# Query products over two pairs of tokens, reordered start, and a three-column maximum for the softmax reference

**Profile.** How to read it: one execution, slowest core, us unless ns; L and a number is a source line. 1 busy time by engine, 2 the same in 40 slices (tenths; PEclk the granted TensorE clock), 3 DMA queues, 4 the chain that set the end, 5 groups by cost and what they waited for, 6 DMA issues and landing times.

```text
span 2466.5 us, 39097 instructions; the slowest of 8 cores (2420.2 to 2466.5 us)
## 1 busy us (share of the span) xinstructions
PE 2314.8 (94%) x10449; PEld 1024.2 (42%) x10468; DVE 1695.7 (69%) x3522; ACT 1157.9 (47%) x2203; POOL 735.4 (30%) x726
## 2 busy tenths in 40 slices
PE   5789999999999999899999999999999799999997
PEld 2334444444444444334344444444444344444443
DVE  6347777777777775644455888888855767777774
ACT  5445555555555555544455333433344344444442
POOL 1333344343434333633343334444430000000000
PEclk9799999999999999978899999999999999999999
DMA  8728887888888888988888899999896634433332
GB/s 259 185 60 201 186 208 185 201 193 194 198 182 201 188 184 208 233 187 176 180 205 200 190 209 220 215 213 222 198 154 158 180 69 86 86 79 76 76 70 69
DMA packets 731927, 418.39 MB, mean 170 GB/s; under 512 B 651840, under 2 KB 651840, under 8 KB 727232
## 3 DMA queue, kind: packets, MB, share of 16 engines
q1 hardware_dynamic: 714048, 333.56, 62.9%
q0 software_dynamic: 15216, 71.85, 10.3%
q10 hardware_dynamic: 2448, 10.49, 1.0%
HBM read 201.86 MB, written 56.62 MB: 105 GB/s over the span
## 4 chain that ended last, share of the span: by engine, by line
PE 62%; DVE 15%; issue 7%; DMA 7%; ACT 5%; SPq 2%; POOL 1%; DVEq 1%; ACTq 0%; POOLq 0%
PE bank L570 28%; PE bank L555 26%; DMA pt<-pbuf 5%; PE bank L672 3%; PE bank L661 3%; DVE s L946 2%; DVE hh L1132 2%; PE bank L547 1%; ACT hq L1444 1%; SPq L1473 1%; DVE z L845 1%; DVE sc L1011 1%; DVE mh L861 1%; DVE sc L1025 1%; ACT pbuf L1288 1%
## 5 line engine op out<-in xcount | busy, mean ns | idle before, releaser
L570 PE MATMUL bank<-vr,pt 128*128 128x512 f16 x4096 | 985.0, 384 | 21.4 <-DMA pt<-pbuf 21.2
L570 PEld LDWEIGHTS bank<-vr,pt 128*128 128x128 f16 x4096 | 403.8, 99 | 520.8 <-issue 78.2
L555 PE MATMUL bank<-kb,qs 128*128 128x512 f16 x2048 | 538.5, 386 | 11.2 <-ACT bank L1342 9.6
L845 DVE SCALAR_TENSOR_TENSOR z<-z,al,bank 128x512 f32<-128x512 f32 x480 | 357.3, 745 | 256.9 <-PE bank L570 248.4
L1288 ACT ACTIVATE pbuf<-bank,nb,kcol 128x512 f16<-128x512 f32 x256 | 198.9, 777 | 673.5 <-DVE nb L866 659.8
L555 PE MATMUL bank<-tb,qs 128*128 128x512 f16 x1536 | 402.0, 385 | 38.4 <-DVE cm L1025 35.5
L402 POOL TENSOR_TENSOR tb<-kb 128x512 f16<-128x512 f16 x128 | 149.8, 1170 | 936.3 <-DMA kb<-vr 917.7
L555 PEld LDWEIGHTS bank<-kb,qs 128*128 128x128 f16 x2048 | 202.7, 99 | 263.3 <-issue 45.0
L555 PEld LDWEIGHTS bank<-tb,qs 128*128 128x128 f16 x1536 | 147.6, 99 | 239.5 <-issue 89.2
L661 PE MATMUL bank<-w1a,xqt 128*128 128x512 fp8e4 x896 | 218.2, 384 | 23.0 <-DMA xqt<-xqb 10.0
L1288 ACT ACTIVATE pbuf<-sc,nb,kcol 128x512 f16<-128x512 f32 x256 | 205.3, 802 | 0.0
(11 more groups left out here) (150 smaller groups left out, 2399.8 us busy)
## 6 DMA issues: line engine op xcount, KB each, us to landing
xb<-x_in SPq DMA_DIRECT2D x124, 512.0 KB, 5.6
xn_scr<-vr SPq DMA_DIRECT2D x128, 256.0 KB, 6.2
vr<-xn_scr SPq DMA_DIRECT2D x128, 256.0 KB, 4.1
wstream<-w1t POOLq DMA_DIRECT2D x32, 1024.0 KB, 7.1
wstream<-w2t POOLq DMA_DIRECT2D x32, 1024.0 KB, 7.4
w_scr<-wo SPq DMA_DIRECT2D x32, 256.0 KB, 4.5
z<-x_in SPq DMA_DIRECT2D x16, 512.0 KB, 5.1
y_out<-osb ACTq DMA_DIRECT2D x16, 512.0 KB, 5.3
```

What stands on the lines that cost most here:

```text
L555: mm = eng.matmul(out[:], qs[:, p, slot, i, :], src(i), start=(first and i == 0), stop=(i == 3), skip_group_check=True)
L570: mm = eng.matmul(ZB[b][:], pt[:, a, s % 2, kt, :], vt(kap, kt // 4)[:, half * 512:half * 512 + 512], start=(kt == 0), stop=(kt == 7))
L845: eng.scalar_tensor_tensor(out=dst, in0=dst, scalar=al[:, a, s % 2:s % 2 + 1], in1=ZB[b][:], op0=ALU.mult, op1=ALU.add).then_inc(d_z, 1)
```

**Old kernel.**

| what | before |
|---|---|
| time, median of 3 | 2450.37 us |
| the profiled execution: time / span of its slowest core (core 4) | 2468.08 / 2466.5 us |
| spans of the 8 cores | 2420.2 to 2466.5 us |
| granted TensorE clock, cores 0-3 / 4-7 (medians) | 0.987 / 0.979 |
| PE busy | 2314.8 us, 94% |
| DVE busy | 1695.7 us, 69% |
| ACT busy | 1157.9 us, 47% |
| POOL busy | 735.4 us, 30% |
| DMA | 418.39 MB, mean 170 GB/s |

**Reference program.**

```python
# x: (1, 16384, 1024) f32
x = x + layernorm(attn(layernorm(x)))
x = x + layernorm(ffn(layernorm(x)))

def attn(x):
    q, k, v = x @ Wq.T + bq, x @ Wk.T + bk, x @ Wv.T + bv
    return softmax(q @ k.T / 32) @ v

def bitlinear(x, W, b):          # ternary weights, 8-bit activations
    w_scale = max(mean(abs(W)), 1e-5)
    Wq = clip(round(W / w_scale), -1, 1) * w_scale
    x_scale = max(max(abs(x), axis=-1), 1e-5)
    xq = clip(round(x * (127 / x_scale)), -128, 127) * (x_scale / 127)
    return xq @ Wq.T + b

def ffn(x):
    return bitlinear(gelu(bitlinear(x, W1, b1)), W2, b2)
```

**Modification.**

- The query products of block `blk` take two pairs of tokens (steps 2 blk and 2 blk + 1) instead of all of one half of four steps. A block waits for its two steps alone, with eight semaphores for eight steps.
- The copy of a query bank is one instruction of 512 columns instead of two of 256.
- 28 query products stand before slot 0; the other four stand between strips of slot 0. The store of `q2` follows in slot 0.
- ScalarE evacuates pieces 0 to 10 of M, VectorE 11 to 15. VectorE takes the statistics of steps 0 to 3 ahead of its pieces; ScalarE's norms and VectorE's query sums have new places.
- The queue of SyncE transposes steps 0 to 3 before it stores them; the stores of later steps come two steps later.
- The two block maxima are written into columns gi and gi+1 of `mh`, and the reference is one maximum over three columns (two for the first group). `dd` is a `tensor_scalar` with the reference as its scalar, and the variance's addition of EPS is two instructions of one column.

```diff
+        ACT_PIECES, DVE_PIECES = list(range(11)), list(range(11, 16))
...
                     lo, hi = kcols(kap, 0), kcols(kap, 1)
-                    eng.wait_ge(s_k[kap % 4], 32 * (g + 1))
+                    eng.wait_ge(s_k[kap % 8], 32 * (g // 2 + 1))
                     eng.tensor_tensor(out=tt[:, 0, :, lo], in0=kk[:, 0:4, hi], in1=kk[:, 0:4, lo],
...
                 for i in range(7, 16):
-                    j = i - 7
-                    if j % 2 == 0:
-                        eng.wait_ge(a_mev, j // 2 + 1)
-                    else:
-                        eng.wait_ge(d_mev, j // 2 + 1)
+                    eng.wait_ge(a_mev, ACT_PIECES.index(i - 7) + 1)
                     product(i, range(8), True)
-                eng.wait_ge(a_mev, 8)
-                eng.wait_ge(d_mev, 8)
+                eng.wait_ge(a_mev, len(ACT_PIECES))
+                eng.wait_ge(d_mev, len(DVE_PIECES))
                 eng.wait_ge(d_kap, 2)
-                for n in range(32):
+
+                def queries(n):
+
                     blk, dc = divmod(n, 8)
-                    if n == 0:
-                        for i in range(4):
-                            eng.wait_ge(s_k[i], 32)
-                    if n == 16:
-                        for i in range(4):
-                            eng.wait_ge(s_k[i], 64)
+                    if dc == 0:
+                        eng.wait_ge(s_k[2 * blk], 32)
+                        eng.wait_ge(s_k[2 * blk + 1], 32)
                     if n >= 8:
                         eng.wait_ge(a_qev, n - 7)
-                    lo = (blk % 2) * 512
+                    lo = (blk % 2) * 256
                     for ec in range(8):
-                        mm = eng.matmul(bank[n % 8][:], m16[:, ec, dc * P:(dc + 1) * P],
-                                        kb[blk // 2][:, ec, lo:lo + 512],
+                        mm = eng.matmul(bank[n % 8].rearrange("p (u q) -> p u q", u=2),
+                                        m16[:, ec, dc * P:(dc + 1) * P],
+                                        kb[blk // 2][:, ec, :].rearrange(
+                                            "p (u q) -> p u q", u=2)[:, :, lo:lo + 256],
                                         start=(ec == 0), stop=(ec == 7))
...
+
+                for n in range(28):
+                    queries(n)
...
-                eng.wait_ge(a_qev, 32)
+                eng.wait_ge(a_qev, 27)
+                eng.wait_ge(d_qs, 4)
                 for s in range(NS):
...
                         for i in range(4):
-                            eng.wait_ge(s_k[i], 32 * (g + 1))
-                    if g % 16 == 0:
-                        eng.wait_ge(d_qs, 4 * (g // 16) + p + 1)
+                            eng.wait_ge(s_k[4 * (g % 2) + i], 32 * (g // 2 + 1))
+                    if g == 16:
+                        eng.wait_ge(d_qs, 4 + p + 1)
                     if s:
...
                     strip(A, p, 0, lambda i: kk[:, i, lo], True).then_inc(p_m1, 1)
+                    if s == 0:
+                        queries(28)
                     if s:
...
                     strip(D, p, 4, lambda i: tt[:, 0, i, :], True).then_inc(p_m5, 1)
+                    if s == 0:
+                        queries(29)
                     if s >= 2:
...
                     strip(B, p, 5, lambda i: tt[:, 1, i, :], False).then_inc(p_m6, 1)
+                    if s == 0:
+                        queries(30)
                     eng.wait_ge(a_t4, s + 1)
                     strip(D, p, 6, lambda i: kk[:, 4 + i, hi], False).then_inc(p_m3, 1)
+                    if s == 0:
+                        queries(31)
+                    if s == 1:
+                        eng.wait_ge(a_qev, 32)
                     if s:
...
                 eng.wait_ge(p_g, 1)
-                eng.tensor_scalar(out=kcol[:, 3:4], in0=bank[7][:, 8:9], scalar1=1.0 / 256.0,
+                eng.tensor_scalar(out=kcol[:, 2:3], in0=bank[7][:, 8:9], scalar1=1.0 / 8.0,
+                                  scalar2=32e-30, op0=ALU.mult, op1=ALU.max).then_inc(dve, c.up())
+                eng.tensor_scalar(out=kcol[:, 0:1], in0=bank[7][:, 8:9], scalar1=1.0 / 256.0,
                                   scalar2=1e-30, op0=ALU.mult, op1=ALU.max).then_inc(dve, c.up())
+                eng.wait_ge(dve, c.n - 1)
+                eng.reciprocal(out=kcol[:, 2:3], in_=kcol[:, 2:3]).then_inc(d_kap, 1)
                 eng.wait_ge(dve, c.n)
-                eng.tensor_single_scalar(out=kcol[:, 0:1], in_=kcol[:, 3:4], scalar=1.0,
+                eng.tensor_single_scalar(out=kcol[:, 1:2], in_=kcol[:, 0:1], scalar=-1.0,
                                          op=ALU.mult).then_inc(dve, c.up())
-                eng.tensor_single_scalar(out=kcol[:, 1:2], in_=kcol[:, 3:4], scalar=-1.0,
-                                         op=ALU.mult).then_inc(dve, c.up())
-                eng.reciprocal(out=kcol[:, 2:3], in_=kcol[:, 3:4]).then_inc(dve, c.up())
-                eng.wait_ge(dve, c.n)
-                eng.tensor_single_scalar(out=kcol[:, 2:3], in_=kcol[:, 2:3], scalar=1.0 / 32.0,
-                                         op=ALU.mult).then_inc(d_kap, 1)
                 eng.wait_ge(d_kap, 1)
...
                     eng.wait_ge(dve, c.n)
-                    eng.tensor_scalar_add(out=vv[:, q, 0, :], in0=mv[:, q, :, 1],
+                    eng.tensor_scalar_add(out=vv[:, q, 0, 0:1], in0=mv[:, q, 0, 1:2],
+                                          scalar1=EPS).then_inc(dve, c.up())
+                    eng.tensor_scalar_add(out=vv[:, q, 0, 1:2], in0=mv[:, q, 1, 1:2],
                                           scalar1=EPS).then_inc(d_var, 1)
...
-                def stats(kap):
+                def stats(kap, last):
                     eng.wait_ge(*x_here(kap))
+                    rows(kap, 0)
+                    if last is not None:
+                        nmr(last)
+                    rows(kap, 1)
                     if kap >= 2:
                         eng.wait_ge(a_norm, 2 * (kap - 1))
-                    rows(kap, 0)
-                    rows(kap, 1)
                     variance(kap)
...
-                evacuate(1)
-                evacuate(3)
-                evacuate(5)
-                stats(0)
-                evacuate(7)
-                nmr(0)
-                stats(1)
-                evacuate(9)
-                nmr(1)
-                stats(2)
+                stats(0, None)
+                stats(1, 0)
+                stats(2, 1)
+                stats(3, 2)
                 evacuate(11)
-                nmr(2)
-                stats(3)
-                evacuate(13)
                 nmr(3)
-                evacuate(15)
+                for i in DVE_PIECES[1:]:
+                    evacuate(i)
                 eng.tensor_tensor(out=bv2[32:33, :], in0=bvf[32:33, :], in1=bv2[32:33, :],
...
                 for kap in range(4, 8):
-                    stats(kap)
+                    stats(kap, None)
                     nmr(kap)
+                eng.wait_ge(a_qev, 8)
+                qsums(0)
+                qsums(2)
                 eng.wait_ge(a_qev, 16)
-                for p in range(4):
-                    qsums(p)
+                qsums(1)
+                qsums(3)
...
                     eng.wait_ge(dve, c.n)
-                    if gi == 0:
-                        eng.tensor_tensor(out=m, in0=cm[:, a, 0:1], in1=cm[:, a, 1:2],
-                                          op=ALU.max).then_inc(dve, c.up())
-                    else:
-                        eng.scalar_tensor_tensor(out=m, in0=cm[:, a, 0:1],
-                                                 scalar=mh[:, t, gi - 1:gi],
-                                                 in1=cm[:, a, 1:2], op0=ALU.max,
-                                                 op1=ALU.max).then_inc(dve, c.up())
+                    eng.reduce_max(out=m, in_=mh[:, t, max(0, gi - 1):gi + 2],
+                                   axis=AX).then_inc(dve, c.up())
                     eng.wait_ge(dve, c.n)
...
                     if gi:
-                        eng.tensor_tensor(out=dd[:, a, q:q + 1], in0=mh[:, t, gi - 1:gi], in1=m,
-                                          op=ALU.subtract).then_inc(d_dd, 1)
+                        eng.tensor_scalar(out=dd[:, a, q:q + 1], in0=mh[:, t, gi - 1:gi],
+                                          scalar1=m, scalar2=None,
+                                          op0=ALU.subtract).then_inc(d_dd, 1)
...
+
+                def block_max(s, a, blk):
+
+                    g, p = divmod(s, 4)
+                    return mh[:, (g // 16) * 8 + 2 * p + a, g % 16 + blk:g % 16 + blk + 1]
...
                                              op1=ALU.max,
-                                             accum_out=cm[:, 0, 1:2]).then_inc(d_c12, 1)
+                                             accum_out=block_max(s, 0, 1)).then_inc(d_c12, 1)
                     eng.wait_ge(d_c12, s + 1)
...
```

(93 more changed lines are left out.)

**Forecast.** The prediction took TensorE to bound the kernel where the change acts, its idle time being what could be won: 2450 - 31 (beginning) - 20 (slots) + 5 (transfers) = 2404 us, range 2384 to 2430 us.

**After the run.** New time over old: 0.968, so faster.

| | before | after |
|---|---|---|
| time, median | 2452.35 us (4 runs, 2443.43 to 2454.61) | 2373.99 us (4 runs, 2367.93 to 2375.73) |
| ratio | 1 | 0.968, 95% interval 0.965 to 0.971 |
| profiled execution, slowest core's span | 2466.5 us | 2366.4 us |
| spans of the 8 cores, mean | 2420.2 to 2466.5, 2437.2 us | 2352.2 to 2366.4, 2359.6 us |
| PE busy on core 4 | 2314.8 us, 94% | 2275.5 us, 96% |

What follows compares the result with a forecast made beforehand.

Steps and rivals of the forecast that it cites:

- the pair of gains that was forecast: TensorE's idle time won in two places: about 31 us at the beginning and 20 us in the slots.
- The beginning: From the end of the products for M through slot 0: shorter query waits, steadier clock, filled slot; about 31 us won.
- the first wait: Before the first query product: two transposes needed instead of four, so queries from about 58.5 us; 13.5 us won.
- the second 6.4 (7.7): Wait before the second half of the queries: later tokens have 13 us per block to arrive; 7.7 us won.
- the clock 5.0 (4): Both query stretches: 30 us against some 27 for steady matmuls, clock no longer falling in the gaps; 4 us won.
- Filling slot 0: Slot 0, 14.6 us long and half waiting, is filled by four query products; 6 us won.
- The slots: TensorE's 35.5 us of waits in 42 slots for VectorE's D-and-B maximum: 20 us won.
- Its reason, that operations with two tensor inputs are held: VectorE's small operations on mh: some held up by a microsecond; new forms reading one tensor each should not be.
- Given back to transfers: Transfers run close to full in the first half and may take back a few microseconds: 5 us.
- The way to the other side: Transposes 0 to 3 no earlier, slots waiting for kb and pt, lower clock: near 2465 us; chance of slower 0.02.

**Why the prediction was wrong: the gain in the slots was counted at 20 us, less 5 given back, and was 40 to 49 us.**

The main cause of the outcome is the pair of gains that was forecast, and the second is much larger than its term. Three small operations of VectorE on one or two elements per partition (the maximum that forms the new softmax reference, the difference dd of two references, and the addition of EPS to the variance) no longer stand still while GpSimd's sums of keys run. With these three put back and the new beginning kept, the kernel took 2416.06 us against 2373.99 us, 42 us more. Against the kernel before, the ratio is 0.988 without them and 0.968 with them: 0.020 of 2450 us is 49 us, and by the mean span of the eight cores it is 40 us (2399.7 against 2359.6). The new beginning is worth the other 28 us.

**The beginning, forecast 31 us.** The first query product was to start at about 58.5 us, since blocks over two pairs of tokens need two transposes and not four. This was right, and it started earlier still: at 53.3 us, 1.4 us behind the products for M, instead of 15.4 us behind them. On core 4, slot 1 started 32.8 us earlier, and the mean of all cores is 28.4 us (157.0 to 128.6 us). The terms, on core 4: the first wait gave 14.1 us (forecast 13.5), the second 6.4 (7.7), and the clock 5.0 (4), as 256 matmuls took 60.5 us before, and 192 take 41.6 now, which makes 55.5 for 256. Filling slot 0 gave some 3 us (6): it took 14.6 us, and takes 18.3 with four query products of 1.7 us each in it, since two waits of 1.2 and 2.1 us towards its end stayed. A term that was not in the sum is the end of the products for M, 4.6 us earlier, of which 2.9 us is their later part starting earlier and 1.7 us is a shorter run of the same matmuls, during 3.4 us of which (39.7 to 43.1 us) the granted clock was at its lower level before. When the third block and the first were made to wait for four steps, all else new, the beginning took 156.2 us again and the kernel 2403.60 us: without the shorter waits the new order of norms and evacuations gives 0.8 us. What these waits would give with the old order no run shows, so the gain is that of the two together.

The clock is seen in windows of core 4 (time, length, busy us and count of PE, weight loads, VectorE, ScalarE, GpSimd, then the granted clock, DMA share and GB/s). Before:

```profile
60.00:70.00 10.00, 0.00 (x0) 0.00 (x0) 5.13 (x15) 0.04 (x1) 1.38 (x2) 0.51 1.14 272
70.00:80.00 10.00, 8.02 (x26) 3.10 (x27) 0.00 (x0) 2.56 (x5) 0.00 (x0) 0.64 0.29 81
...
110.00:120.00 10.00, 9.95 (x36) 4.05 (x37) 8.76 (x8) 3.69 (x10) 9.71 (x9) 0.76 0.46 149
```

After:

```profile
60.00:70.00 10.00, 10.00 (x48) 4.55 (x47) 1.47 (x7) 8.28 (x10) 0.69 (x1) 1.00 1.09 276
110.00:120.00 10.00, 8.70 (x40) 3.62 (x38) 3.52 (x10) 3.94 (x8) 4.56 (x5) 1.00 0.34 141
```

A value of 1.00 is 2.4 GHz. Behind the idle stretch from 56.6 to 72.0 us the matmuls before began at 1.2 GHz; after, TensorE does not stop for longer than 2.2 us between 53 and 122 us, and up to 120 us the granted clock stays at 1.00.

**The slots, forecast 20 us.** TensorE's waits for VectorE's maximum over the logits in banks D and B were listed with 35.5 us on core 4, and 20 us of it was to go, without a reason for that share. This is the step that failed, by its size. Nearly all of it went: 4.5 us are left there, and by the mean of the eight cores 39.2 us became 3.8 us. And the list was not the whole loss: slots 4 to 59 alone became 32.5 us shorter, and slots 87 to 119, which the forecast did not look at, 7.5 us. With the three operations put back those two stretches took 744.0 and 431.1 us, with the change 714.1 and 421.0, 40 us together. The better estimate was to be had from a slot's own matmuls: seven strips that start 0.86 us apart and four products of p v that take 1.73 us each make 12.9 us, a slot took 13.57 us, and the distance of 0.6 us times the 55 slots in which VectorE also makes statistics is 33 us. Every core now runs these slots in 12.98 us.

**Its reason, that operations with two tensor inputs are held.** It is right for two of three. With dd alone back as a `tensor_tensor`, slots 32 to 59 took 356.4 us against 350.6 us; with the combined maximum alone back, 358.2 us. Both inputs must be in SBUF for this: the maximum of D, with one tensor in a PSUM bank and one in SBUF, lasted 692 ns whether a sum of GpSimd ran at its start or not. But the old addition of EPS reads one tensor, of two columns, and is held as well: put back alone it lasted 510 ns on average (two single-column additions last 154 and 144 ns) and the same slots took 352.8 us; the forecast had no term for it. The other half of the proof is the kernel before with GpSimd's sums made one column wide: with all old operations it ran these slots in 350.1 us, and the operations lasted 220, 150 and 172 ns. So the cause is the overlap with GpSimd, and neither the number of operations nor their length: the new dd is the longer one of the two when undisturbed (204 against 150 ns).

The Trainium skill, "SBUF — State Buffer", section "Who interferes with whom", says that VectorE reads the second of two SBUF inputs over a port that it shares with GpSimd, that a VectorE instruction in a two-port mode takes that pair of ports too, that whoever comes first has it for the whole instruction, and that `tensor_reduce` never contends. This case's traces agree: the held maximum ended 0.02 us after GpSimd's sum, and the new reduction over three columns lasted 155 to 159 ns in all 100 cases between 200 and 850 us, 48 of them begun during a sum. The Trainium skill, "VectorE: DVE Perf Modes", section "What auto-detection actually checks", names as conditions of a two-port mode a single source, source and destination in SBUF, and outermost dimensions above one that are both even, or equal. The two-column addition meets them and was held; the single-column ones have no such dimension and were not. That this mode is why it is held is an inference: no run here shows the mode itself.

**Given back to transfers, forecast 5 us.** Little or nothing was. All eight cores run slots 4 to 59 in 714.1 to 714.2 us, and no transfer is waited for there, at a DMA share of 0.82 to 0.94 in windows of 100 us on core 4. The waits for the transposed p over the whole run went from 21.2 to 13.4 us on core 4 and from 11.4 to 18.1 us on core 0; by the mean of the eight cores they went from 12.5 to 14.8 us, and cores of one run differ by more than that (6.2 to 21.2 us before).

**The way to the other side** that was named, transposes as late as before and waits for transfers, did not come about; the third block's transposes were the closest to it, with a wait of 1.3 us.

The gain of 7.8 us that the mean of the cores shows in slots 59 to 87 belongs to none of these terms. In the profiled execution of the kernel before, cores 4 and 5 were granted a clock of 0.91 there and took 424 and 423 us; the other six took 389.7 us on average, against 390.3 us after, and with the three operations put back it was 388.8 us. On the slowest core this makes up 25 of the 100 us between the two profiled spans. Why the clock fell on those two cores stays open.

**What to carry to other kernels.**

When the mean duration of a tiny VectorE operation is more than its least one (354 against 150 ns here), compare its start with GpSimd's tensor operations; give it one SBUF tensor input of a single column, or make it a reduction, and let other inputs come as pointer scalars. Size such a gain as the distance of a stage from the bound engine's own work, times the number of stages, and not as a guessed share of the listed waits. Where a product needs N transposes before it starts, cut its blocks along the order in which these land.

**What the runs showed of the hardware that was not expected.**

- A two-column f32 `tensor_scalar` lasted 510 ns on average beside GpSimd's 128x512 sums and 172 ns without them; two one-column ones last 154 and 144 ns with them.
- The holding goes both ways: in the kernel before, six of GpSimd's eight sums beside VectorE's query sums (111 to 122 us on core 4) lasted 1.33 us instead of 1.15, and VectorE's query sums 1.19 to 1.37 us instead of 0.42.
- Slots without a collision repeat to 0.1 us in 714 us over eight cores, in three of these kernels (the changed one, the one that waits for four steps, and the old one with narrow sums), while slots 59 to 87 spread by 10 to 40 us over the cores in them and in the kernel before.
